# Two more expert tiles inside the edge loop of a graph and mixture-of-experts kernel, and another sharing of the final combining

## The edit

Two tiles (38 and 39) are computed by `extra`: tile 38 ahead of the loop's first step, tile 39 between iterations 8 and 9 of 19. The stored tiles become 30, in 15 pairs; 13 are kept, 6 go directly. The pairs' expert rows and their x are loaded by separate DMAs into separate buffers, three of each; the next load of expert rows is issued without a wait for the store of the sums. VectorE calls `output` at 3.1 and 2.4 of estimated cost instead of 3.4 and 2.9. The first expert weights are loaded earlier in the stage ahead of the loop, and the clearing of `sums` comes after the first one-hot matrices. The three `extra` below are those of ScalarE, VectorE and TensorE, in this order.

```diff
-FA = STEPS * EP // NE
-NOUT, KEEP = 28, 13
+LOOPED = STEPS * EP // NE
+EXTRA = (0, 9)
+FA = LOOPED + len(EXTRA)
+NOUT, KEEP = 30, 13
...
-            pool.wait_ge(S["mm"], NT)
             for e in range(NE):
                 pool.dma_start(expert["w1"][:, :, e, :], ew1[e, :, :].rearrange("(c p) f -> p c f", p=P)).then_inc(S["ex"], 16)
+            pool.wait_ge(S["mm"], NT)
...
+                def extra(x):
+                    for e in range(NE):
+                        gelu(EXTRA[x] * SETS * EP + x * NE + e, e)
...
+                extra(0)
                 turned(0, 0)
                 turned(1, 1)
                 weights(0, 0)
-                with act.Fori(0, FI - 1) as i:
-                    body(i)
-                body(FI - 1, last=True)
+                with act.Fori(0, EXTRA[1]) as i:
+                    body(i, NE)
+                extra(1)
+                with act.Fori(EXTRA[1], FI - 1) as i:
+                    body(i, 2 * NE)
+                body(FI - 1, 2 * NE, last=True)
...
+                def extra(x):
+                    n = EXTRA[x] * SETS * EP
+                    if x:
+                        for p in range(EP):
+                            output(n - EP + p, NE - EP + p, x * NE)
+                    for e in range(NE):
+                        output(n + e, e, x * NE, LOOPED + x)
...
                 for j in range(3):
                     onehots(j, j)
+                v.memset(sums[:, :], 0.0).then_inc(S["ev"], 2 * ST)
                 step_exponents(0, 0, 0)
-                body(0, first=True)
+                extra(0)
+                body(0, NE, first=True)
...
+                def extra(x):
+                    n = EXTRA[x] * SETS * EP + x * NE
+                    for e in range(NE):
+                        up(LOOPED + x, n + e, e)
+                        if x or e >= EP:
+                            down(n + e - EP, (e - EP) % NE)
...
+                extra(0)
                 pe.wait_ge(S["id"], 1)
                 step_turn(0, 0)
                 step_turn(1, 1)
                 step_destinations(0, 0, 0)
...
-                        x = yx[q % F][:, a, NE * D:NX]
-                        v.scalar_tensor_tensor(x, yx[q % F][:, a, e * D:(e + 1) * D], gate[:, q * TG + a, e:e + 1], x,
+                        x = xs[q % F][:, a, :]
+                        v.scalar_tensor_tensor(x, ys[q % F][:, a, e * D:(e + 1) * D], gate[:, q * TG + a, e:e + 1], x,
                                                ALU.mult, ALU.add).then_inc(r_add, 1)
...
-            if spent >= 3.4 and done[0] < UK:
+            if spent[0] >= 3.1 and done[0] < UK:
...
-            if spent >= 2.9 and done[0] < U:
+            if spent[0] >= 2.4 and done[0] < U:
...
-                         yx[q % F][:, :, NE * D:NX]).then_inc(r_out[q % F], 16)
-            if q >= 1 and q - 1 + F < Q:
-                sp.wait_ge(r_out[(q - 1) % F], ((q - 1) // F + 1) * 16)
-                load(q - 1 + F)
+                         xs[q % F]).then_inc(r_out[q % F], 16)
+            if q + F < Q:
+                load_y(q + F)
+                sp.wait_ge(r_out[q % F], (q // F + 1) * 16)
+                load_x(q + F)
```

More of the change, by code:

```diff
@@ L1785, in gat_edges @@
             W = PIECES * 2 * HEADS
+            PER_LOOP = SETS * EP // NE
             ident_bf = sb("ident_bf", [P, P], BF16, m)
@@ L1831, in _ @@
                 sp.sem_inc(S["yfree"], NE)
[L1832 to L1839, removed]
+                for lo, hi, before in ((0, EXTRA[1] * PER_LOOP, NE), (EXTRA[1] * PER_LOOP, NOUT, 2 * NE)):
+                    with sp.Fori(lo, hi) as i:
+                        for e in range(NE):
+                            n = i * NE + e
+                            sp.wait_ge(S["y"], n + before + 3)
+                            sp.dma_start(yx_dram[bass.ds(i, 1), :, e * D:(e + 1) * D].rearrange("a p d -> (a p) d"),
+                                         y_sb[:, e, :]).then_inc(S["yst"], 16)
+                            sp.wait_ge(S["yst"], (n + 1) * 16)
+                            sp.sem_inc(S["yfree"], 1)
                 left = sp.value_load(ed["left_i"][0:1, 0:1], min_val=0, max_val=1)
@@ L1899, in gelu, with body @@
                     last.then_inc(S["hh"], 1)
-                def body(i, last=False):
+                def extra(x):
+                    for e in range(NE):
+                        gelu(EXTRA[x] * SETS * EP + x * NE + e, e)
+                def body(i, before, last=False):
                     for s in range(SETS):
@@ L1909, in body @@
                         for p in range(EP):
-                            gelu(j * EP + p, (s * EP + p) % NE)
+                            gelu(j * EP + p + before, (s * EP + p) % NE)
                         if not last or s + 2 < SETS:
@@ L1944, in _ @@
                 v.tensor_copy(ident_bf[:, :], ident[:, :]).then_inc(S["id"], 1)
-                v.memset(sums[:, :], 0.0).then_inc(S["ev"], 2 * ST)
                 def onehots(j, s):
@@ L1997, in evacuate, with output @@
                                         ALU.add).then_inc(S["ev"], 1)
-                def output(n, e, tile=None):
-                    dve.wait_ge(S["ymm"], n + 3)
+                def output(n, e, before, tile=None):
+                    dve.wait_ge(S["ymm"], n + before + 3)
                     if tile is None:
@@ L2012, in step_exponents, with body @@
                     exponents(s, S["zch"], j, S["z"])
-                def body(i, first=False, last=False, keep=False):
+                def extra(x):
[5 more added lines that the diff above has]
+                        output(n + e, e, x * NE, LOOPED + x)
+                def body(i, before, first=False, last=False, keep=False, fresh=False):
                     for s in range(SETS):
@@ L2025, in body @@
                             step_exponents(i if s + 1 < SETS else i + 1, j + 1, (s + 1) % SETS)
-                        if not first or s > 0:
-                            tile = i * (SETS * EP // NE) + (s - 1) * EP // NE
+                        if not first and not fresh or s > 0:
+                            tile = i * PER_LOOP + (s - 1) * EP // NE
                             for p in range(EP):
-                                output((j - 1) * EP + p, ((s - 1) * EP + p) % NE,
+                                output((j - 1) * EP + p, ((s - 1) * EP + p) % NE, before,
                                        tile if keep and s > 0 or keep == 2 else None)
@@ L2033, in _ @@
                     onehots(j, j)
+                v.memset(sums[:, :], 0.0).then_inc(S["ev"], 2 * ST)
                 step_exponents(0, 0, 0)
-                body(0, first=True)
[L2036 to L2039, removed]
+                extra(0)
+                body(0, NE, first=True)
+                KI = NOUT // PER_LOOP
+                with dve.Fori(1, EXTRA[1]) as i:
+                    body(i, NE)
+                extra(1)
+                body(EXTRA[1], 2 * NE, fresh=True)
+                with dve.Fori(EXTRA[1] + 1, KI) as i:
+                    body(i, 2 * NE)
+                body(KI, 2 * NE, keep=1)
                 with dve.Fori(KI + 1, FI - 1) as i:
-                    body(i, keep=2)
-                body(FI - 1, last=True, keep=2)
+                    body(i, 2 * NE, keep=2)
+                body(FI - 1, 2 * NE, last=True, keep=2)
                 evacuate(STEPS - 1, SETS - 1)
                 for p in range(EP):
-                    output((STEPS - 1) * EP + p, ((SETS - 1) * EP + p) % NE, FA - 1)
+                    output((STEPS - 1) * EP + p, ((SETS - 1) * EP + p) % NE, 2 * NE, LOOPED - 1)
                 left = dve.value_load(ed["left_i"][0:1, 0:1], min_val=0, max_val=1)
@@ L2133, in down, with body @@
                     last.then_inc(S["ymm"], 1)
-                def body(i, first=False, last=False):
+                def extra(x):
+                    n = EXTRA[x] * SETS * EP + x * NE
+                    for e in range(NE):
+                        up(LOOPED + x, n + e, e)
+                        if x or e >= EP:
+                            down(n + e - EP, (e - EP) % NE)
+                def body(i, before, last=False):
                     for s in range(SETS):
@@ L2138, in body @@
                         for p in range(EP):
-                            up(i * (SETS * EP // NE) + s * EP // NE, j * EP + p, (s * EP + p) % NE)
-                            if not first or s > 0:
-                                down((j - 1) * EP + p, ((s - 1) * EP + p) % NE)
+                            n = j * EP + p + before
+                            up(i * PER_LOOP + s * EP // NE, n, (s * EP + p) % NE)
+                            down(n - EP, ((s - 1) * EP + p) % NE)
                         if not last or s + 2 < SETS:
@@ L2151, in _ @@
                 step_destinations(0, 0, 0)
[L2152 to L2155, removed]
+                with pe.Fori(0, EXTRA[1]) as i:
+                    body(i, NE)
+                extra(1)
+                with pe.Fori(EXTRA[1], FI - 1) as i:
```

(62 more changed lines are left out.)

## What the kernel has to compute

```python
x = x + _L0_gnn_ref(src, dst, _layernorm(x), ...)
# second part, on the layernormed x:
e = leaky_relu(a_src[src] + a_dst[dst], 0.2)
ee = exp(e - segment_max(e, dst)[dst])
alpha = ee / (segment_sum(ee, dst)[dst] + 1e-16)
agg = segment_sum(h[src] * alpha[:, :, None], dst) + b_gat
scores = layernorm(agg, ln_gamma, ln_beta).mean over heads
topk_s, topk_i = top_k(scores, 2);  w = softmax(topk_s)
for ei in range(4):
    g = where(topk_i == ei, w, 0).sum(-1)
    hh = gelu(x @ W1[ei] + b1[ei])
    out = out + g[..., None] * (hh @ W2[ei] + b2[ei])
x = x + out
```

## The kernel as it stood

| what | us |
|---|---|
| median of 3 runs | 2569.25 |
| the profiled execution, its own time | 2568.01 |
| its span in the profile | 2566.0 |
| TensorE (PE) busy over the span | 2134.7 (83%) |
| VectorE (DVE) busy | 1477.6 (58%) |
| GpSimd (POOL) busy | 1630.1 (64%) |
| edge loop, 2000 to 2060 us: PE, DVE, ACT, POOL busy of 60 | 51.86, 30.95, 36.90, 45.37 |
| last stage, 2400 to 2420 us: PE, DVE, POOL busy of 20 | 13.11, 18.88, 5.29 |
| last stage, 2440 to 2460 us: PE, DVE, POOL busy of 20 | 15.32, 19.64, 13.68 |
| last stage, 2460 to 2480 us: PE, DVE, POOL busy of 20 | 15.84, 16.95, 5.18 |
| last stage, 2500 to 2520 us: PE, DVE, POOL busy of 20 | 20.00, 7.22, 0.00 |

### Its profile

The page is one execution under the profiler, slowest core; times in us unless marked ns, Lnnn a source line. Parts: engine busy times, 40 slices in busy tenths (PEclk is TensorE's granted clock), DMA queues, the critical chain, the costliest instruction groups (busy, mean ns, idle before and its releaser), DMA issues. The chain is left out here.

```text
span 2566.0 us, 51399 instructions
## 1 busy us (share of the span) xinstructions
PE 2134.7 (83%) x16664; PEld 1978.3 (77%) x16664; DVE 1477.6 (58%) x4180; ACT 1184.1 (46%) x2826; POOL 1630.1 (64%) x1661
## 2 busy tenths in 40 slices
PE   6668888888899699999666695888888888888889
PEld 5657788887888699999556674787777777777878
DVE  8867757655544555676753255455554554554882
ACT  6333334444443633333333333566656666565532
POOL 6167777766663477777777701777777777776230
PEclk9998899999998899999877787999999999999999
DMA  3233344454444566565533325111111111101470
GB/s 112 68 117 98 100 155 154 155 186 147 141 167 135 177 188 194 182 196 156 192 99 102 105 80 113 27 36 36 34 36 36 34 38 34 14 9 8 159 252 21
DMA packets 176490, 275.52 MB, mean 107 GB/s; under 512 B 67302, under 2 KB 130724, under 8 KB 175172
## 3 DMA queue, kind: packets, MB, share of 16 engines
q0 software_dynamic: 67088, 138.05, 19.1%
q1 hardware_dynamic: 81064, 128.01, 15.3%
q10 hardware_dynamic: 28172, 7.34, 1.3%
HBM read 203.22 MB, written 70.06 MB: 107 GB/s over the span
## 5 line engine op out<-in xcount | busy, mean ns | idle before, releaser
L1850 POOL DMA_INDIRECT nrow<-node_tab,eidx x608 | 578.3, 951 | 203.9 <-issue 184.7
L779 PE MATMUL ps_agg<-oh,msg 128*128 128x128 f32 x3840 | 556.3, 306 | 147.3 <-DMA msg<-table,src_i 138.9
L779 PEld LDWEIGHTS ps_agg<-oh,msg 128*128 128x128 f32 x3840 | 529.6, 219 | 180.6 <-issue 145.7
L887 POOL DMA_INDIRECT msg<-table,src_i x488 | 481.9, 987 | 187.4 <-issue 142.6
L1185 POOL DMA_INDIRECT msg<-table,src_i x472 | 469.0, 994 | 206.5 <-issue 139.2
L2131 PE MATMUL ps_ey<-big,ehid 128*128 128x256 f32 x1216 | 296.5, 387 | 102.0 <-DVE y_keep L2007 101.9
L854 ACT ACTIVATE oh<-iota,nrel 128x128 f32<-128x128 f32 x488 | 156.0, 391 | 401.0 <-PE ps_agg L779 393.9
L2131 PEld LDWEIGHTS ps_ey<-big,ehid 128*128 128x128 f32 x1216 | 221.0, 192 | 138.6 <-issue 88.8
L1157 ACT ACTIVATE oh<-iota,nrel 128x128 f32<-128x128 f32 x472 | 150.7, 390 | 374.2 <-PE ps_agg L779 367.9
L2123 PE MATMUL ps_eh<-agg,big 128*128 (+1 forms) x2432 | 304.9, 279 | 3.0 <-ACT ehid L1897 3.0
L2123 PEld LDWEIGHTS ps_eh<-agg,big 128*128 128x128 f32 x2432 | 290.4, 192 | 14.2 <-ACT ehid L1897 3.3
(11 more groups left out here) (300 smaller groups left out, 3316.8 us busy)
## 6 DMA issues: line engine op xcount, KB each, us to landing
a_tab<-big SPq DMA_DIRECT2D x9, 3136.0 KB
big<-a_tab SPq DMA_DIRECT2D x63, 448.0 KB, 3.7
msg<-table,src_i POOLq DMA_INDIRECT x960, 2.9
yx_dram<-y_keep SPq DMA_DIRECT2D x112, 128.0 KB
agg<-yx_dram SPq DMA_DIRECT2D x10, 1280.0 KB, 6.5
table<-x_sb SPq DMA_DIRECT2D x14, 896.0 KB, 4.1
nrow<-node_tab,eidx POOLq DMA_INDIRECT x608
x_sb<-in_x ACTq DMA_DIRECT2D x2, 3072.0 KB
```

Source lines behind the costliest of these rows:

```text
L779: last = t_.matmul(ps[:, h * WIN:(h + 1) * WIN], msg[:, t, h * P:(h + 1) * P], oh[:, t, :], start=(t == 0), stop=(t == GT - 1), skip_group ...
L887: nc.gpsimd.indirect_dma_start(msg[s][:, t, :], None, g["table1"], bass.IndirectOffsetOnAxis(ap=g["src_i"][:, at:at + 1], axis=0)).then_in ...
L1850: nc.gpsimd.indirect_dma_start(nrow[s][:, t, :], None, node_tab, bass.IndirectOffsetOnAxis(ap=idx[s][:, t:t + 1], axis=0)).then_inc(done, 16)
```

## On the chip

Run time went down by 1.5%.

The kernel with the change takes 2529.14 us, the median of 5 runs (2527.19 to 2533.85), against 2569.25 us before: a ratio of 0.9848 with a 95% interval of 0.9831 to 0.9866, so 40 us less.

What follows compares the result with a forecast made beforehand. GpSimd's gathers were taken to bound the edge loop, VectorE's combining with its loads and then TensorE the last stage. Last stage -42, middle tile +7, earlier weights -5 us gave 2529 us, range 2508 to 2550.

Steps and rivals of the forecast that it cites:

- The edge loop is paced by gathers: Edge loop: GpSimd issues row gathers back to back, 0.94 us plus 0.30 us of issue each, eight making the 10 us step.
- The first extra tile: Start of the edge loop: four pairs moved to where TensorE had been idle for 30.58 us, counted as 0.
- The second extra tile: Middle of the edge loop: four pairs, 14 us of TensorE, half hidden by waiting work, +7 us.
- Loading the first expert weights earlier: Stage before the edge loop: the earlier load may shorten it, taken as -5 us.
- The last stage shrinks by 42 us: Last stage: 46 us less dense TensorE work, with combining's end 4 us later, gains about 42 us.
- Combining ends 4 us later: Last stage: combining ends near 2502 us, then five pairs instead of about 18 remain, 13 x 3.51 = 46 us less.
- The fifteenth pair of stored tiles: Last stage, combining: +8 VectorE operations; six take 5.09 us beside GpSimd's adds and 2.46 us without.
- A load of 7.10 us on the chain: Last stage: the chain runs first through VectorE's combining and its loads, with one wait of 7.10 us.
- way to the slower side: Both moved tiles delay gathers fully (+28 us), last stage sheds only 28 us, gains 7 us wait: 2576 us; slower 0.03.
- That loads no longer wait for a store: Last stage: loads of expert rows no longer wait for the store of the sums; no separate size given.

## Looking back

### Why the prediction was right in its total, and where its terms were off

The main cause of the 40 us: 28 us of TensorE's work left a last stage that TensorE ends, and cost nothing in the edge loop, whose pace is GpSimd's gathers. With the two extra tiles and the fifteenth pair of stored tiles, but the old order of loads and the old spacing of VectorE's emptying operations, the kernel took 2545.95 us, 23.7 us less than the 2569.64 us of the kernel before, run beside it. With the fifteenth pair and the new loads and spacing, but without extra tiles, it took 2560.21 us, 9.4 us less. All together gave 40 us.

- The edge loop is paced by gathers that GpSimd issues back to back, 0.94 us plus 0.30 us of issue each. Right: the 608 gathers took 762.4 us from first to last before, 759.5 us after, and 762.0 to 763.2 us in four variants with parts of the change undone, one of them without extra tiles.
- The first extra tile, ahead of the loop's first step, costs nothing, as TensorE sat idle there. Right: TensorE had waited 30.58 us at the loop's start and now begins the expert matmuls there. The indices of the loop's fourth step were still ready 7.65 us ahead of their first gather, where it had been 17.04 us before.
- The second extra tile, in the middle of the loop, costs 7 us, half of its 14 us. This step failed: it cost nothing. Indices for gathers are ready 17 us ahead (17.08 us in the step before the tile), so GpSimd kept its 0.30 us of issue between gathers right through the tile; behind it the lead was down to 1.64 and 1.33 us. Computing that tile twice showed the limit: 14.7 us more, and one gather that waited 13.40 us for its index and then began 0.75 us after it was ready. So less than 1 us of the lead was left to spare.
- Loading the first expert weights earlier saves 5 us ahead of the loop. This term had no row behind it, and it failed too: ScalarE sits idle for 12.42 us just before the loop with the earlier load, 12.93 us in the kernel before and 12.75 us in the variant with the load at its old place, and the loop began at 1599.6, 1596.9 and 1601.7 us by its first gather. In all three ScalarE starts again 3.4 us after the table of destinations has landed in HBM, a store that was issued at 1584.43, 1581.25 and 1586.22 us and took 10.7, 11.2 and 11.0 us; the code ends the stage behind that store. The last weights had landed about 10 us earlier in the kernel before (issued at 1567.28 us, 14.5 us), so the stage did not end with them. No run moved that store; that it ends the gap is read from the order in time and from the code, and not tested.
- The last stage shrinks by 42 us. It was 39.3 us, from 186.7 to 147.4 us. That the total came out to within 1 us is luck: a cost of 7 us in the loop that did not come stands against a saving of 5 us ahead of it that did not come either, and 3 us too much in the last stage.
- Combining ends 4 us later, near 2502 us, with five pairs of a tile and an expert left, instead of about 18 before. It ended at 2503.7 us, 2.7 us later than the 2501.0 us of before. TensorE then had the second layers of six pairs still to begin, against 18 before (VectorE had seven results still to empty, against 20). So 12 pairs less, 12 x 3.51 = 42 us, and 2.7 us later make 39 us, which is the stage's gain; the forecast had 13 pairs and 4 us.
- The fifteenth pair of stored tiles adds eight VectorE operations, which are slow beside GpSimd's adds. Their cost was about as forecast, 0.80 us each beside the adds (0.85 us in the kernel before) and 0.41 us alone.
- A load of 7.10 us on the chain was taken for a wait of VectorE. It is the whole time of that load; VectorE was at other work for most of it and waited 0.62 us at its end, and in the whole stage 8.4 us for loads, at most 3.2 us at once. The forecast's sum does not use the 7 us, only its way to the slower side does.
- That loads no longer wait for a store was told, but given no price of its own. With the old order of loads alone put back, the last stage grew by 5.4 us and VectorE's waits for loads went from 2.4 to 13.8 us; with the old spacing alone put back, it grew by 5.2 us. With both put back it grew by 15.9 us: with eight pairs fewer and the old pacing, TensorE waited 24.3 us in that stage, more than the 18.5 us before the change, and 11.0 us with the new pacing. So the better pacing keeps part of the freed 28 us from returning as waits.
- The way to the slower side, gathers held up in full by both tiles and combining paced by its loads, did not happen in either half. Computing the middle tile twice did hold up a gather, and undoing the order of loads alone did bring VectorE's waits for loads back.

### What to carry to other kernels

Look for the stage that an engine ends at a steady pace, and move that engine's work into a stage that another engine paces; then check the hand-off, since the freed time returns as waits unless the next engine in line is re-paced with it. How much a paced stage takes for free is set by how far ahead its pacing engine has been fed, not by the mover's idle share: here indices were ready 17 us ahead, one 14 us tile at a place was free, and a second one came out almost in full. A total that agrees says little about its terms; compare them one by one with the traces.

### What the runs showed of the hardware

TensorE's clock fell behind some of its longer waits. With the extra tiles but the old loads and the old spacing, the granted clock from 2460 to 2480 us was 0.83 (0.50 from 2472 to 2478 us), and eight matmuls after a wait of 6.96 us took 3.38 us, where those after waits of 1.04 us took 1.97 us in the kernel after, at 1.00 in the same window:

```profile
2460.00:2480.00 20.00, 11.61 (x69) 10.34 (x68) 14.31 (x29) 6.58 (x20) 9.62 (x11) 0.83 0.77 260
```

So a wait can cost TensorE more than its length, with part of what follows at the lower of its two levels, 1.2 in place of 2.4 GHz. The length of a wait does not decide it: after 2.54 us sixteen matmuls of the first expert layer took 3.43 us in the kernel after and 2.05 us in the one without extra tiles. The Trainium skill ("TensorE: Matmul & The Clock Gate", section "What's actually happening") says that the throttled state is the default and that activity releases it; the window and the row agree.
